# Pair buckets with half of the relations, a last norm from row statistics, folded ranks and other places for the side steps

### What does this kernel compute?

```python
# 6250 nodes x 128 features, 106250 edges sorted by dst, 4 edge types
src, dst = edge_index
norm = dis[src] * dis[dst]                       # dis = 1/sqrt(in-degree)
h = x
for W, b in ((W0, b0), (W1, b1), (W2, b2)):      # three graph layers
    h = relu(segment_sum((h @ W)[src] * norm[:, None], dst) + b)
x = layernorm(x + log_softmax(h, axis=1))

ew = (edge_weight - min) / (max - min + 1e-8)
def rgcn(x, W, root, bias):                      # two relation layers
    m = sum((edge_type == r)[:, None] * (x[src] @ W[r]) for r in range(4))
    return segment_sum(m * ew[:, None], dst) + x @ root + bias
h = relu(rgcn(x, W1, root1, b1))
return layernorm(x + rgcn(h, W2, root2, b2))
```

### What was edited?

There are 40 buckets in place of 36. Bucket b of 40 holds the edges from source tiles 2p and 2p+1 (p = b mod 20) with relations 0 and 1 (b < 20) or 2 and 3 (b >= 20), so a key product has 224 columns and goes to one half of the accumulator, and a pick is made for each of the two tiles of a bucket. The gathered tiles are 4 in place of 5. Ranks are added in two folds of halves before the reduction. The last norm takes mean and variance from `bn_stats`, and its scaling runs a chunk later. In the blocks of the second and third graph layer the side steps stand after tiles 4, 14, 24, 34 and 43 in place of tiles 13, 20, 27, 34 and 41.

```diff
@@ -65,26 +65,33 @@
 WIN = 112
-BUCKETS = 36
+BUCKETS = 40
+PAIRS = BUCKETS // 2
 CAP = 32
 BT = BUCKETS * CAP // P
-OT = 5
+OT = 4
...
 KEYS = R * WIN
+HALF_KEYS = KEYS // 2
 LATE = PARTS - EARLY
...
+FOLDS = 2
 VALS = 6
...
+BESIDE_TILES = (4, 14, 24, 34, 43)
...
@@ -294,7 +301,7 @@
         iota16 = sb("iota16", [P, KEYS], F16)
-        own_p = sb("own_p", [P, 1])
+        own_p = sb("own_p", [P, 2])
         ones16 = sb("ones16", [P, 2], F16)
...
@@ -315,6 +322,8 @@
                                             for k in range(6))
+        at = CT * R * F + 6 * NODE_TILES
+        moments = tab[:, at:at + 6 * CT].rearrange("p (t n) -> p t n", n=6)
         tiny = sb("tiny", [P, 64])
...
@@ -347,6 +356,8 @@
+        bucket_iota = off_f[:, 0:half_hot].bitcast(F16).rearrange("p (g k) -> p g k", k=PT)
         over16 = in_bucket.rearrange("p s n -> p (s n)")[:, 0:TILES]
...
@@ -367,23 +378,25 @@
         part_rows = kept[:, 0:DEPTH * OT * F].rearrange("p (k f) -> p k f", f=F)
-        keys_hot = dis[:, 0:BT * KEYS].bitcast(F16).rearrange("p (s t n) -> p s t n", s=2, t=BT)
-        at = BT * KEYS
+        keys_hot = dis[:, 0:BT * HALF_KEYS].bitcast(F16).rearrange("p (s t n) -> p s t n", s=2, t=BT)
+        at = BT * HALF_KEYS
         whots = dis[:, at:at + 2 * OT * WIN].rearrange("p (s t n) -> p s t n", s=2, t=OT)
...
         at += 2 * KEYS
+        picks = [dis[:, at:at + BT * P].bitcast(F16).rearrange("p (a n) -> p a n", a=2)]
+        at += BT * P
         assert at <= NODES
...
         picks_kept = hT[:, at:at + 2 * BT * F].bitcast(F16).rearrange("p (s a t f) -> p s a t f", s=2, a=2, t=BT)
+        recs = kept[:, DEPTH * OT * F:DEPTH * OT * F + DEPTH * REC].rearrange("p (q n) -> p q n", q=DEPTH)
         at = ACC + 2 * NODES + 2 * BT * P
-        recs = big[:, at:at + DEPTH * REC].rearrange("p (q n) -> p q n", q=DEPTH)
-        assert at + DEPTH * REC <= NODE_TILES * GB
+        assert at <= NODE_TILES * GB
         spare = big[:, ACC + 2 * NODES:at].bitcast(F16)
-        picks = spare[:, 0:2 * BT * P].rearrange("p (s n) -> p s n", s=2)
+        picks.append(spare[:, 0:2 * BT * P].rearrange("p (a n) -> p a n", a=2))
         lists = spare[:, 2 * BT * P:4 * BT * P].rearrange("p (s n) -> p s n", s=2)
...
@@ -1046,13 +1059,16 @@
                     t = c * CT + j
-                    a = act.activation(xres[:, t, :], z_of(c)[:, j, :], ACT.Copy, scale=rstd[:, t:t + 1])
+                    a = act.activation(xres[:, t, :], z_of(c)[:, j, :], ACT.Identity, scale=rstd[:, t:t + 1],
+                                       bias=mean[:, t:t + 1])
                 a.then_inc(out_ready, 1)
...
             def last_norm(c):
-                squares(c, CHUNKS + c)
                 root(c, CHUNKS + c)
-                scale_rows(c)
+                if c > 0:
+                    scale_rows(c - 1)
+                if c == CHUNKS - 1:
+                    scale_rows(c)
...
@@ -1098,7 +1114,8 @@
             then(v.tensor_copy(iota16[:, :], iota[:, 0:KEYS]))
-            then(v.tensor_scalar(own_p[:, :], w4_i[:, 0:1], 1.0 / DW, None, ALU.mult))
+            then(v.tensor_scalar(own_p[:, 0:1], w4_i[:, 0:1], 1.0 / DW, None, ALU.mult))
+            then(v.tensor_scalar(own_p[:, 1:2], own_p[:, 0:1], float(P), None, ALU.add))
...
@@ -1213,15 +1230,17 @@
                 v.wait_ge(hops.picked, at.count(BANKS, BANKS * (PARTS * d + 1)))
-                v.tensor_scalar(picks[:, at.s, :], lists[:, at.s, :], own_p[:, 0:1], None, ALU.is_equal)\
-                 .then_inc(hops.picks_made, 1)
+                for which in range(2):
+                    pick = v.tensor_scalar(picks[at.s][:, which, :], lists[:, at.s, :], own_p[:, which:which + 1], None,
+                                           ALU.is_equal)
+                pick.then_inc(hops.picks_made, 1)
...
                 for t in tiles:
-                    hot = v.tensor_scalar(keys_hot[:, at.s, t, :], iota16[:, :], recs[:, at.q, ST + t:ST + t + 1],
+                    hot = v.tensor_scalar(keys_hot[:, at.s, t, :], iota16[:, 0:HALF_KEYS], recs[:, at.q, ST + t:ST + t + 1],
                                           None, ALU.is_equal)
...
@@ -1462,16 +1481,23 @@
                 temp = in_kept(TILES * (VALS // 2 + 1) + TILES // 2, TILES)
-                then(v.tensor_scalar(slot_i, rel_i[:, :], 9, None, ALU.logical_shift_right))
+                half16 = vals[:, :, 5]
+                then(v.tensor_scalar(slot_i, rel_i[:, :], 1, 1, ALU.logical_shift_right, ALU.bitwise_and))
+                then(v.tensor_copy(half16, slot_i))
+                then(v.tensor_scalar(slot_i, rel_i[:, :], 10, None, ALU.logical_shift_right))
+                then(v.scalar_tensor_tensor(half16, slot_i, float(PAIRS), half16, op0=ALU.is_ge, op1=ALU.max))
+                then(v.scalar_tensor_tensor(slot_f, half16, float(PAIRS), slot_i, op0=ALU.mult, op1=ALU.add))
                 then(v.tensor_scalar(temp, off_f, 0.0, None, ALU.is_lt))
...
                                             op0=ALU.is_lt, op1=ALU.add))
-                then(v.scalar_tensor_tensor(grp16, temp, float(NONE + 1), slot_i, op0=ALU.mult, op1=ALU.add))
-                then(v.tensor_scalar(slot_i, rel_i[:, :], 2, P - 1, ALU.logical_shift_right, ALU.bitwise_and))
+                then(v.scalar_tensor_tensor(grp16, temp, float(NONE + 1), slot_f, op0=ALU.mult, op1=ALU.add))
+                then(v.tensor_scalar(slot_i, rel_i[:, :], 2, 2 * P - 1, ALU.logical_shift_right, ALU.bitwise_and))
                 then(v.tensor_copy(vals[:, :, 3], slot_i))
-                then(v.tensor_scalar(slot_i, rel_i[:, :], R - 1, None, ALU.bitwise_and))
+                then(v.tensor_scalar(slot_i, rel_i[:, :], R // 2 - 1, None, ALU.bitwise_and))
                 then(v.scalar_tensor_tensor(vals[:, :, 4], slot_i, float(WIN), off_f, op0=ALU.mult, op1=ALU.add))
...
@@ -1480,6 +1506,7 @@
                 then(v.tensor_scalar(vals[:, :, 2], temp, 2.0 ** 11, None, ALU.mult))
+                then(v.tensor_copy(bucket_iota, iota16[:, 0:BUCKETS].unsqueeze(2).to_broadcast([P, BUCKETS, PT])))
                 then(v.memset(mask16, 1.0))
...
@@ -1490,8 +1517,7 @@
                 v.tensor_tensor(hot.rearrange("p (g k) -> p g k", k=PT),
-                                iota16[:, 0:BUCKETS].unsqueeze(2).to_broadcast([P, BUCKETS, PT]),
-                                of_part(at, grp16).unsqueeze(1).to_broadcast([P, BUCKETS, PT]), ALU.is_equal)\
+                                bucket_iota, of_part(at, grp16).unsqueeze(1).to_broadcast([P, BUCKETS, PT]), ALU.is_equal)\
                  .then_inc(bucket_found, 1)
...
@@ -1506,9 +1532,15 @@
                 v.tensor_tensor(ranks_t, ranks_t, in_bucket[:, at.s, :], ALU.mult).then_inc(rank_picked, 1)
-                v.wait_ge(rank_picked, at.count(1, 1))
+                left = BUCKETS
+                for n in range(FOLDS):
+                    left //= 2
+                    v.wait_ge(rank_picked, at.count(FOLDS + 1, n + 1))
+                    v.tensor_tensor(ranks[:, 0:left, :], ranks[:, 0:left, :], ranks[:, left:2 * left, :], ALU.add)\
+                     .then_inc(rank_picked, 1)
+                v.wait_ge(rank_picked, at.count(FOLDS + 1, FOLDS + 1))
                 with nc.allow_low_precision(reason="whole numbers up to 1664 are exact in float16"):
-                    v.tensor_reduce(of_part(at, rank16), ranks_t.rearrange("p (g k) -> p k g", k=PT), AX.X, ALU.add)\
+                    v.tensor_reduce(of_part(at, rank16), ranks[:, 0:left, :].rearrange("p g k -> p k g"), AX.X, ALU.add)\
                      .then_inc(rank_kept, 1)
...
@@ -1516,7 +1548,7 @@
                 then(v.scalar_tensor_tensor(over16, rank16, 0.0, over16, op0=ALU.is_equal, op1=ALU.add))
-                then(v.scalar_tensor_tensor(over16, grp16, float(NODE_TILES), over16, op0=ALU.is_lt, op1=ALU.mult))
+                then(v.scalar_tensor_tensor(over16, grp16, float(NONE), over16, op0=ALU.is_lt, op1=ALU.mult))
                 v.tensor_tensor_scan(over_so_far, mask16, over16, 0.0, ALU.mult, ALU.add).then_inc(over_ready, 1)
...
@@ -1731,14 +1763,37 @@
+            def halves_of(c):
+                even_mean, even_sq = moments[:, :, 1], moments[:, :, 2]
+                odd_mean, odd_sq = moments[:, :, 4], moments[:, :, 5]
+                v.tensor_tensor(of_chunk(ssum, c), even_mean, odd_mean, ALU.subtract)
+                v.tensor_tensor(of_chunk(mean, c), even_mean, odd_mean, ALU.add)
+                then(v.tensor_tensor(of_chunk(var, c), even_sq, odd_sq, ALU.add))
+                then(v.scalar_tensor_tensor(of_chunk(ssum, c), of_chunk(ssum, c), 0.25, of_chunk(ssum, c),
+                                            op0=ALU.mult, op1=ALU.mult))
+                then(v.scalar_tensor_tensor(of_chunk(var, c), of_chunk(var, c), 1.0 / F, of_chunk(ssum, c),
+                                            op0=ALU.mult, op1=ALU.add))
...
                 v.sem_inc(z_ready, 1)
-                row_means(c)
-                centre(c)
```

(36 more changed lines are left out.)

### Where does the old version spend its time?

The page is one execution under the profiler, slowest core; times in us unless marked ns, Lnnn a source line. Parts: engine busy times, 40 slices in busy tenths (PEclk is TensorE's granted clock), DMA queues, the critical chain, the costliest instruction groups (busy, mean ns, idle before and its releaser), DMA issues.

```text
span 2343.9 us, 64465 instructions
## 1 busy us (share of the span) xinstructions
PE 2099.4 (90%) x20992; PEld 1351.1 (58%) x20992; DVE 1957.7 (84%) x5366; ACT 1049.5 (45%) x2463; POOL 725.7 (31%) x757
## 2 busy tenths in 40 slices
PE   7589999999999997799994889999999799999992
PEld 6456666666444444445452357777775377777772
DVE  7699999995898896887888578888885488888885
ACT  0177777774000001000002756666665466666654
POOL 1101111110000000000002067777772267777760
PEclk9769999999999998899997999999999999999995
DMA  3024444436988884677742544333344433333431
GB/s 102 22 97 193 192 192 192 180 168 264 310 267 266 262 274 145 188 247 246 245 138 65 198 112 102 100 100 100 99 101 134 155 93 99 100 101 99 100 81 55
DMA packets 124398, 362.58 MB, mean 155 GB/s; under 512 B 46290, under 2 KB 54204, under 8 KB 122524
## 3 DMA queue, kind: packets, MB, share of 16 engines
q1 hardware_dynamic: 93340, 315.68, 39.9%
q0 software_dynamic: 21104, 43.69, 7.7%
q10 hardware_dynamic: 9872, 2.15, 0.5%
HBM read 251.73 MB, written 109.71 MB: 154 GB/s over the span
## 4 chain that ended last, share of the span: by engine, by line
PE 50%; DVE 27%; issue 16%; DVEq 2%; ACT 2%; DMA 1%; POOL 0%; SPq 0%; ACTq 0%; POOLq 0%
PE pc L1835 19%; DVE kept L1425 8%; PE pb L1846 6%; PE pa L1822 6%; PE pb L1853 4%; PE pa L2056 4%; PE pw L1924 2%; DVE kept L1492 2%; PE pb L1924 2%; DVE kept L1420 2%; PE pa L1996 2%; DVE kept L1550 2%; DVE kept L1504 1%; DVE kept L1556 1%; DVEq L1425 1%
## 5 line engine op out<-in xcount | busy, mean ns | idle before, releaser
L717 POOL DMA_INDIRECT kept<-rel_table,big x640 | 624.9, 976 | 374.7 <-issue 191.4
L2056 PE MATMUL pa<-big,g 128*128 128x448 f16 x2744 | 543.2, 355 | 4.8 <-issue 4.8
L1835 PE MATMUL pc<-dis,hT 128*128 128x448 f16 x2304 | 462.2, 355 | 0.0
L2056 PEld LDWEIGHTS pa<-big,g 128*128 128x128 f16 x2744 | 263.3, 99 | 238.7 <-issue 12.0
L788 ACT ACTIVATE pa<-pa,big 128x128 f32<-128x128 f32 x1024 | 274.6, 356 | 251.2 <-PE pa L1822 240.2
L1835 PEld LDWEIGHTS pc<-dis,hT 128*128 128x128 f16 x2304 | 216.4, 98 | 203.2 <-issue 6.4
L1224 DVE TENSOR_SCALAR dis<-iota,big 128x448 f16<-128x448 f16 x1152 | 323.9, 345 | 0.0
L1425 DVE TENSOR_SCALAR kept<-iota,kept 128x196 f16<-128x196 f16 x1568 | 319.1, 282 | 0.0
L1996 PE MATMUL pa<-big,g 128*128 128x448 f16 x1372 | 315.9, 353 | 0.8 <-POOL big L740 0.8
L1231 DVE TENSOR_TENSOR hT<-pa,hT 128x512 f16<-128x512 f32 x256 | 175.2, 685 | 98.5 <-ACT hT L788 97.7
L788 ACT ACTIVATE big<-pw 128x784 f32 (+2 forms) x245 | 190.6, 778 | 84.7 <-PE pw L2013 40.3
(11 more groups left out here) (293 smaller groups left out, 2636.8 us busy)
## 6 DMA issues: line engine op xcount, KB each, us to landing
big<-a_dram SPq DMA_DIRECT2D x196, 784.0 KB, 4.3
a_dram<-big SPq DMA_DIRECT2D x14, 5488.0 KB, 15.2
big<-list_dram SPq DMA_DIRECT2D x128, 288.0 KB, 3.5
rel_table<-big SPq DMA_DIRECT2D x98, 256.0 KB, 2.0
kept<-rel_table,big POOLq DMA_INDIRECT x640
big<-rec_dram SPq DMA_DIRECT2D x128, 30.5 KB
out<-big SPq DMA_DIRECT2D x6, 448.0 KB
rec_dram<-kept ACTq DMA_DIRECT2D x64, 30.5 KB, 2.9
```

What stands on the lines that cost most here:

```text
L717: pool.indirect_dma_start(out=part_rows[:, at.q * OT + t, :], out_offset=None, in_=rel_tables[d], in_offset=bass.IndirectOffsetOnAxis(ap=r ...
L1835: mm = pe.matmul(pc[:, at.s, 0:KEYS], picks_kept[:, at.s, half, t, :], keys_hot[:, at.s, t, :], start=(t == 0 and half == 0), stop=(t == B ...
L2056: mm = pe.matmul(pa[:, s, 0:GB], g16[:, half, h, :], a_blocks[:, s, h, :], start=(h == 0 and half == 0), stop=(h == NODE_TILES - 1 and hal ...
```

### How fast was the old version?

| what | before |
|---|---|
| time, median of three runs | 2344.81 us |
| profiled execution, its time / its span | 2345.68 us / 2343.9 us |
| mean granted TensorE clock | 0.953 of full |
| busy PE / DVE / ACT / POOL over the span | 2099.4 / 1957.7 / 1049.5 / 725.7 us |
| 1512 to 1762 us (first relation layer), 250 us: busy PE / DVE / ACT / POOL | 249.89 / 217.97 / 160.01 / 186.16 us |
| the same, granted clock, share of the DMA engines | 1.00, 0.40 |
| 350 to 1180 us (graph layers), 830 us: busy PE / DVE, DMA share | 749.71 / 715.01 us, 0.68 |
| starts of one slot step to the next on DVE in the third graph layer | 3.91 us |
| mean of one on DVE, 128x1664 float16 (L1550) / 128x1092 (L1556) | 1.89 / 1.30 us |
| mean of one on DVE for ranks: L1492 / L1497 / L1504 / L1508 / L1511 | 0.65 / 1.13 / 0.62 / 0.44 / 1.00 us |
| TensorE, slot sums of one part (L2042 x13) / rank sums of one part (L2033) | 0.67 / 0.23 us |

### What was predicted before the run?

The prediction took TensorE, running without a gap, as the bound in the relation stage. Its terms, 41 + 18 + 6 - 11 - 5 - 1 = 48 us less, gave 2297 us, with 2272 to 2322 us in 8 cases of 10.

### What happened to the run time?

Change in run time: -1.3%.

| | before | after |
|---|---|---|
| time, median | 2344.97 us | 2314.57 us |
| all runs | 2344.3 to 2345.2 us | 2308.2 to 2318.2 us |
| span of the profiled execution | 2343.9 us | 2312.2 us |
| busy PE / DVE / ACT / POOL | 2099.4 / 1957.7 / 1049.5 / 725.7 us | 2053.0 / 1936.8 / 1087.3 / 602.5 us |
| mean granted TensorE clock | 0.953 | 0.952 |

The ratio is 0.9868 (95% interval 0.9856 to 0.988): 1.3% faster, 30.4 us by the medians. The single runs after the change spread over 10 us, those before over 1 us.

What follows compares the result with a forecast made beforehand.

Steps and rivals of the forecast that it cites:

- TensorE's sum per part: Relation stage: keys 1.55 us less, picks 1.39 us more, gathered tiles 0.22 us less; together 0.38 us less per part.
- The allowance for new waits: Relation stage: 0.32 us counted per part instead of 0.38, for some new waits; 128 parts give 41 us.
- The last norm: Last norm: statistics replace three passes and a square; a chunk takes 4.4 us for 7.24, seven chunks 18 us less.
- The third graph layer: Third graph layer: first step stands behind 5 tiles for 14; a block takes 24.3 us for 23.39, 11 us more over 12.
- The second graph layer: Second graph layer: earlier steps bring 6 us less; making buckets adds about five passes over 832 elements, 5 us more.
- More source tiles, 1 us: Four more source tiles were to cost 1 us more.

### Why was the prediction right in its direction and too large in its size?

The forecast was 2297 us (2272 to 2322), 48 us less; measured were 2314.57 us, 30.4 us less by the medians and 31.7 us by the spans.

The main cause of the gain is the shorter part on TensorE, which is busy throughout the relation layers' loops: 20 key products of 224 columns take 2.02 us where 18 of 448 took 3.51, against picks of 2.35 us for 1.13, and a part falls from 6.55 to 6.15 us. Over both layers, first key product to the end, that brought 37.4 us; the last norm brought 13.5 us; the new places of the side steps took 12.8 us back in the third graph layer. With the buckets, keys and picks alone the kernel took 2340.8 us, the same as before within the measurement: they brought 35.6 us in the relation layers and cost 25.3 us in the second graph layer, where rank steps of 520 columns for 468 and the making of the buckets lie on VectorE. The folded rank sums and the prepared comparison table paid nearly all of that back: with them, and the side steps in their old places, that layer took 322.6 us for 321.0 before. The new places were a loss on the whole: with the old ones put back the kernel took 2305.6 us, 0.9843 of its time before, where the whole change took 0.9868.

The spans fell 16 us less than forecast. Of that, 7.7 us lie in the relation layers with the stretches ahead of them (32.3 us less, where 41 less 1 had been forecast), 4.5 us in the last norm, 2.8 us in the second and third graph layer, and 1.2 us ahead of them, which was not explained.

**TensorE's sum per part: right.** The forecast reckoned keys 1.96 us, picks 2.53 us, 0.22 us off the gathered tiles, in all 0.38 us less per part. In the loop it was 0.41 us in one layer and 0.37 us in the other.

**The allowance for new waits: the step that failed.** The forecast took 0.06 us off per part, 8 us in all, for some new waits. In the loop none came: VectorE's pass over the second pick fitted, and TensorE stayed without a gap. What came was 22.0 us of gaps, for 2.0 us before, where TensorE runs code for the first time: at the start of each layer and in its last parts, which are unrolled. (One of them, 2.8 us, stands ahead of the first pick, where the kernel before had its 2.0 us.) A part now has 188 products where it had 100 (and 8 more in every second part), and the gaps in the unrolled ends come 381 products apart, all but the last of the first layer. With the loop one turn longer, so that four of these parts run from the loop's code, the kernel took 2300.8 us with the order of all work unchanged, 11 us less by the ratios; with a loop body of 8 parts it took 2480.1 us, and the instruction queue moved 244 packets for 63. 128 parts at 0.39 us would have been 50 us. Less the 20 us of new gaps, and with 3.4 us of waits for VectorE at the layers' starts that fell away (6.5 us for 9.9), that is about 33 us, near the 32.3 us measured.

The Trainium skill, Runtime: NRT & Kernel Launch, section Instruction fetch mechanics, says that TensorE's instruction memory holds 2048 instructions, is refilled in blocks of 16 KiB (256 instructions), and that the cost of crossing a block is mostly hidden. The traces agree with the block: 63 packets of the instruction queue moved 1.03 MB, 16.3 KB each. They agree with the size as far as they go: a product is two records, product and weight load, so a body of 4 parts has 4 x 188 plus 16 products, 1536 records, and it is kept; one of 8 parts has 3072, and it isn't. The products between two gaps, 125 or 126, 250, 376 or 381, are at two records each about one, two or three blocks. On the cost the traces differ: 0.8 to 2.5 us a gap in the unrolled ends, beside picks of which 32 take 0.45 us; before the change, with 100 products in a part of 6.5 us, the unrolled parts had no such gap. The section also says that kernels prefer full unrolling where possible; here four parts more in the loop and fewer unrolled made the kernel 11 us faster.

**The last norm: right mechanism, size off.** The forecast put a chunk at 4.4 us for 7.24 and seven chunks at 18 us less. The first three chunks took 4.5 to 5.3 us for 7.24, but the next two, which the forecast counted like them, took 3.9 us for 6.3. From the first chunk's start to the last one's the norm gained 14.4 us. Missed was the end, which became 0.9 us longer: scaling runs a chunk late, so ScalarE has 14 scalings in 5.49 us to do where 7 in 2.15 us closed the kernel, and with a bias they start 0.39 us apart for 0.29.

**The third graph layer: the wait right, the sum right by luck.** The forecast said that the first slot step, after 5 tiles in place of 14, would make TensorE wait about 2.4 us in each block (4.3 less 1.9), so that a block takes 24.3 us for 23.39 and the layer 11 us more. The wait is 2.54 to 2.73 us, and the layer 12.8 us longer; with the old places back it took 390.1 us for 404.4. But a block takes 23.75 and 23.95 us in turn for 23.39 and 23.55, so 0.4 us more and not 0.9: each of the five slot sums was counted with 0.67 us, and each holds the next products up by 0.50. The nine blocks in the midst cost 3.3 us. The other 9.5 us lie at the layer's ends, which the forecast did not count: TensorE waited 17.09 us for the first slots in place of 13.49, the block behind them took 25.39 us for 23.32, the last two 23.7 and 23.6 for 22.4 each, and the stretch behind the blocks 1.2 us more.

**The second graph layer: right sum of two wrong sizes.** Forecast were 6 us less from the blocks and 5 us more from the buckets. The blocks gained 1.0 us each over twelve, 12 us: with the old places put back a block took 20.81 us, so 0.76 us of it, 9 us in twelve, come from the places, and 0.25 us from rank steps that are 0.1 us shorter, since the comparison fell to 0.44 us and took back the wider steps. But the making of the buckets put VectorE's scaling of the first block 8.1 us later (619.13 for 611.00 us, less 1.2 us by which the layer began later, so 6.9 us of its own), and TensorE, whose first rank step now stands after tile 4, waited 10.62 us for it; with the old places it waited 7.32 us. The third block began 52.6 us after the first, for 41.5: the buckets cost 11 us and not 5.

**More source tiles, 1 us: about right.** Table to first key product grew by 3.7 us. Of these, 1.1 us lie ahead of the first pick, 0.7 us of it a longer wait. The rest are the doubled picks of the first two parts, which stand ahead of the first key product and belong to the sum per part; TensorE was idle between them for 3.3 us in place of 3.9.

### What carries over to other kernels?

Where an engine is without a gap, count its instructions as well as their columns: doubling short products can leave the loop faster and yet cost time wherever the code is run once or the body outgrows what is kept, so look in the trace for gaps inside a run that has no wait in it, and at the packets of the instruction queue. Keep unrolled starts and ends of such a loop as short as the data allow. A side step should stand in TensorE's order where the other engine can have it ready: spacing evenly in tiles is not spacing evenly in time when the first step starts only after the block before is scaled. Here the even spacing gained 9 us in the blocks of one layer and lost 3.3 us to a longer wait at that layer's start and 14.3 us in the next.

### What did the runs show of the hardware that had not been expected?

- In code run for the first time and dense in short products, TensorE's gaps stand a fixed count apart, 381 products and their weight loads in the unrolled ends, and last 0.8 to 2.5 us there; with 100 products in a part of 6.5 us instead of 188 in 6.15 us, the same ends had none. A loop of 4 parts (768 products a turn) shows none after its first turn, and no packet on the instruction queue; one of 8 parts shows them in every turn, with 44 packets in 200 us.
- A gap can cost more than itself. After 2.48 us without work the granted clock was 0.63 over the next 4.6 us, so in part at 1.2 GHz instead of 2.4, and 20 key products took 2.84 us for 2.02; after the next gap, of 2.22 us, they took 2.02. After the wait of 10.62 us in the second graph layer it was 0.50, the 1.2 GHz level, for 3.4 us, and 20 products took 6.54 us where later ones take 3.79.
- Where one operand of a comparison repeats each element 13 times by a stride of zero, 468 columns took 0.65 us and 520 columns 0.69; with that operand written out, 520 columns took 0.44 us. The Trainium skill, VectorE: DVE Perf Modes, section What auto-detection actually checks, names 16-bit operands with step 1 as the condition for two elements per cycle. The traces agree in the direction: the same comparison is 1.6 times as fast.
- The runs of kernels with many such gaps spread by 8 to 10 us, those of the longer loop by 3.5 us. That the gaps' lengths make the spread was not tested.
